# Layer 3 attention: chunks whose sums VectorE takes whole while GpSimd splits keys, and the pieces three chunks apart

### What is the reference?

```python
Qp = Q @ Wq + bq
K1p = K1 @ Wk1 + bk1;  K2p = K2 @ Wk2 + bk2      # 1500 keys each, K1 = K2 = the context
V1p = K1p @ Wv1 + bv1; V2p = K2p @ Wv2 + bv2
K_ = concat(heads(K1p), heads(K2p));  V_ = concat(heads(V1p), heads(V2p))   # 16 heads of 8
scores = einsum('bqd,bkd->bqk', Q_, K_) / sqrt(128)
A = softmax(scores, axis=1)                      # over the 56 queries
out = Q_ + einsum('bqk,bkd->bqd', A, V_)
```

### What does the change do?

The pieces of keys of sets 2 and 3 move from every second to every third step, the first three pieces of values of set 2 move to later steps, and in a chunk at whose step a piece of keys is projected GpSimd does not fold: VectorE sums its 896 values at once. In addition the first subtraction of a piece waits for the second subtraction of the same piece of the set before.

```diff
     def rest_keys(pool, n, i, piece):
 
         pool.wait_ge(rounded[i], PIECES * n + piece + 1)
+        if i == 0 and n > 0:
+            pool.wait_ge(rests[1], PIECES * (n - 1) + piece + 1)
...
-    KEYS_AT = [(), (0, 1, 2), (6, 8, 10), (12, 14, 16)]
-    VALUES_AT = [(), (3, 4, 5), (17, 19, 21), (29, 31, 33)]
+    KEYS_AT = [(), (0, 1, 2), (6, 9, 12), (15, 18, 21)]
+    VALUES_AT = [(), (3, 4, 5), (23, 25, 27), (29, 31, 33)]
...
+    def whole(m):
+
+        return bool(pieces_at(KEYS_AT, m))
+
+    def folds_to(m):
+
+        return sum(not whole(z) for z in range(m + 1))
...
             def total(m):
 
-                v.wait_ge(fold_done, m + 1)
+                if whole(m):
+                    v.wait_ge(exped, m + 1)
+                    v.tensor_reduce(sums[:, m % RING, :], heads(pr[:, m % RING, :]), X, ALU.add).then_inc(sum_done, 1)
+                    return
+                v.wait_ge(fold_done, folds_to(m))
                 v.tensor_reduce(sums[:, m % RING, :], folded[:, m % FOLD_RING, :].rearrange("p (h q) -> p h q", h=HEADS),
                                 X, ALU.add).then_inc(sum_done, 1)
...
-                if FOLD_LAG <= m < TOTAL + FOLD_LAG:
+                if FOLD_LAG <= m < TOTAL + FOLD_LAG and not whole(m - FOLD_LAG):
                     fold(m - FOLD_LAG)
```

### What does the profiler show before the change?

One profiled execution on the slowest core, in us unless ns is written; L12 is line 12 of the kernel. 1 busy time (PEld: TensorE's weight loads), 2 busy tenths in 40 slices (PEclk: granted clock), 3 DMA queues, 4 the chain that ended last, 5 costly groups with the idle time before them and its releaser, 6 DMA issues. The chain is left out here.

```text
span 539.8 us, 10372 instructions; the slowest of 8 cores (537.2 to 539.8 us)
## 1 busy us (share of the span) xinstructions
PE 427.2 (79%) x3929; PEld 276.4 (51%) x3929; DVE 398.6 (74%) x905; ACT 280.2 (52%) x492; POOL 192.1 (36%) x213
## 2 busy tenths in 40 slices
PE   7999999998777877975374899986568778888823
PEld 3556765753234745754373587862455335454311
DVE  2665577987757697995595968746548999999954
ACT  3536245444426877853123589655437675646610
POOL 5228123620002523600031001006407899768800
PEclk9888888888776888996875699995569999999966
DMA  8702710183000152504998009500525460600000
GB/s 222 188 1 55 150 54 2 42 197 102 1 1 1 47 137 47 151 2 132 253 209 182 5 1 171 164 1 0 142 74 137 94 172 1 168 7 2 1 0 5
DMA packets 14397, 44.83 MB, mean 83 GB/s; under 512 B 2554, under 2 KB 2794, under 8 KB 14236
## 3 DMA queue, kind: packets, MB, share of 16 engines
q1 hardware_dynamic: 14348, 44.18, 33.9%
HBM read 25.10 MB, written 0.06 MB: 47 GB/s over the span
## 5 line engine op out<-in xcount | busy, mean ns | idle before, releaser
L2875 ACT ACTIVATE probs<-ps 125x896 f32<-125x896 f32 x48 | 43.9, 914 | 31.9 <-PE ps L2830 31.7
L2950 POOL TENSOR_TENSOR folded<-probs 125x448 f32<-125x448 f32 x48 | 54.4, 1134 | 7.4 <-ACT probs L2875 6.2
L2897 DVE TENSOR_REDUCE top<-ps 125x16 f32<-125x896 f32 x48 | 51.9, 1081 | 3.4 <-PE ps L2814 3.3
L2830 PE MATMUL ps<-own_head,minus_top_T 128*128 128x448 bf16 x96 | 26.4, 357 | 7.5 <-ACT minus_top_T L2867 7.5
L411 ACT ACT_TABLE_LOAD x18 | 23.1, 1283 | 14.5 <-PEq L1687 11.1
L1922 DVE CUSTOM_DVE_ANT_0 parts_region<-ps,side_rows,l2a_row_floor 112x1000 f32<-112x1000 f32 x16 | 20.1, 1258 | 13.8 <-PE ps L1728 13.6
L1846 ACT ACTIVATE l1a_probs_T<-ps 125x448 f32<-125x448 f32 x48 | 23.1, 547 | 13.5 <-PE ps L1743 13.5
L2909 DVE TENSOR_REDUCE sums<-folded 125x16 f32<-125x448 f32 x48 | 29.1, 607 | 0.3 <-POOL folded L2950 0.3
L2814 PEld LDWEIGHTS ps<-q_blocks,k_rows 128*128 128x128 bf16 x384 | 23.5, 98 | 10.5 <-issue 2.0
L2844 PE MATMUL ps<-probs,v_scaled 125*32 125x224 f32 x384 | 27.7, 362 | 1.2 <-POOL v_scaled L2960 1.2
L1452 POOL TENSOR_SCALAR tok_tmp<-scratch 128x500 f32<-128x500 f32 x6 | 3.6, 603 | 67.9 <-ACT scratch L1346 67.9
(11 more groups left out here) (416 smaller groups left out, 1151.1 us busy)
## 6 DMA issues: line engine op xcount, KB each, us to landing
k_rows<-parts_region SPq DMA_DIRECT2D x48, 187.5 KB, 11.4
k_rows<-k_parts SPq DMA_DIRECT2D x48, 187.5 KB, 3.9
side_rows<-in_fside SPq DMA_DIRECT2D x5, 656.2 KB, 19.5
experts<-in_experts SPq DMA_DIRECT2D x8, 384.0 KB, 7.5
parts_region<-in_ctxT SPq DMA_DIRECT2D x4, 750.0 KB, 6.3
side_rows<-in_fside SPq DMA_DIRECT2D x1, 1968.8 KB, 11.2
k_rows<-in_pack_l1a SPq DMA_DIRECT2D x2, 752.0 KB, 14.8
side_rows<-in_ctxT SPq DMA_DIRECT2D x2, 750.0 KB, 7.7
```

The costliest lines, as they stand in the source:

```text
L2830: ins = pe.matmul(heads(pair_of(m)[:, a, :]), minus_T[:, m % SLOTS_S].rearrange("p a n -> p (a n)"), own_head[:, a * HEADS // 2:(a + 1) * ...
L2875: act.activation(pr[:, m % RING, :].rearrange("p (a n) -> p a n", a=2), pair_of(m)[0:CH], ACT.Exp).then_inc(exped, 1)
L2897: v.tensor_reduce(top[:, m % FOLD_RING, :].rearrange("p (a h) -> p a h", a=2), pair_of(m)[0:CH].rearrange("p a (h q) -> p a h q", q=S), X, ...
L2950: pool.tensor_tensor(folded[:, m % FOLD_RING, :].rearrange("p (h q) -> p h q", h=HEADS), z[:, :, 0:S // 2], z[:, :, S // 2:S], ALU.add).th ...
```

### How long did it take before?

| what | us |
|---|---|
| median of 3 executions (lowest to highest) | 541.54 (541.11 to 542.65) |
| the profiled execution: time / span of its slowest core | 541.61 / 539.8 |
| VectorE, first to last `top` reduction of a chunk | 404.7 to 507.9 |
| stretch 435 to 440: busy VectorE / GpSimd / ScalarE / TensorE | 5.00 / 5.00 / 3.66 / 3.99 |
| stretch 465 to 470: busy VectorE / GpSimd / ScalarE / TensorE | 5.00 / 4.42 / 3.11 / 4.39 |
| granted TensorE clock in all stretches from 404 to 515 | 1.00 |

### Faster or slower?

| | before | changed |
|---|---|---|
| median of 15 executions (lowest of each), us | 541.53 (540.79) | 543.54 (541.62) |
| the profiled execution: span of its slowest core, us | 539.8 | 541.1 |
| first to last `top` reduction, us | 103.2 | 105.0 |
| busy GpSimd / VectorE over the span, us | 192.1 / 398.6 | 182.5 / 400.7 |

The account below looks back on a forecast made before the run. GpSimd was taken to bound chunks 6 to 24, nearly level with VectorE after the change. Gains of 5.8 us there and 1 at chunks 0 to 2, less 3 behind chunk 24, gave 3.8: 537.8 us, range 534.2 to 541.0.

Parts of the forecast that it names:

- GpSimd bounds the kernel before while pieces are in work: Attention loop, chunk 6 to 24: GpSimd has no idle time, 5.36 us for two chunks with a piece every two.
- Three chunks, one of them with a piece of keys, at 6.4 us, and the 18 from chunk 6 to 24 at 38.4: Chunk 6 to 24, changed: GpSimd 5.8 and VectorE 5.7 us per three chunks, plus waits; 5.8 us less over 18.
- The dropped fold makes room: Chunk 6 to 24: a fold of 1.13 us leaves GpSimd every third chunk; VectorE pays 0.47 more per whole sum.
- About 3 us come back behind chunk 24: Behind chunk 24: three moved pieces of values cost about 1 us each in the faster loop; 3 us given back.
- About 1 us of gain at chunks 0 to 2, from a GpSimd that was full: Chunks 0 to 2: whole sums add 1.4 us to VectorE, take 3.4 off GpSimd; about 1 us gained.
- GpSimd's added wait, for an older piece, costs nothing: First subtraction of a piece: the added wait costs nothing, as the subtraction it names is far behind.
- The sum reaches the end of the kernel: Tail after the attention: it follows serially, so the whole gain of 3.8 us reaches the kernel's end.
- The strongest way to the other side: VectorE held every chunk as before, nine longer sums cost 4.2 us: about 545.5 us; slower by over 0.3% given 0.09.

### Why was the prediction wrong?

The change took the kernel from 541.5 to 543.5 us, 1.6 us slower by the ratio, where 3.8 us of gain were forecast. The main cause: where the change should have freed the loop, VectorE had become the limit, and a small operation of VectorE was still held up for some 0.9 us in two of every three chunks by GpSimd's running instruction. So the 18 chunks that should have given 5.8 us gave nothing, and the 2.5 us that the displaced pieces of values cost further on were left uncovered. A period of three chunks is 7.41 us, against the 6.4 that were forecast: 5.7 of VectorE's own work (0.47 of it for summing all 896 values where GpSimd does not fold) and 0.93 + 0.81 of holding. With that operation written as a reduction, which was never held, the period fell to 6.25 us and the kernel from 543.5 to 536.8 us.

Between starts of `top`, VectorE's reduction to the largest value of each head, in us ("freed" has the small operation as a reduction, "spacing alone" moves the pieces but folds every chunk, "whole sums alone" drops folds but leaves the pieces in place):

| kernel | chunk 0 to 6 | 6 to 24 | 24 to 47 | sum |
|---|---|---|---|---|
| before | 15.15 | 44.16 | 43.87 | 103.18 |
| changed | 14.39 | 44.27 | 46.35 | 105.01 |
| spacing alone | 15.15 | 42.25 | 46.51 | 103.91 |
| whole sums alone | 14.39 | 43.85 | 43.87 | 102.11 |
| before, freed | 13.43 | 42.27 | 42.88 | 98.58 |
| changed, freed | 14.37 | 38.61 | 44.78 | 97.76 |

- **GpSimd bounds the kernel before while pieces are in work: right in the main.** With the hold taken away GpSimd was still busy for all of a two-chunk period, 5.03 us in place of 5.10. It was not full over all 18 chunks, as forecast, but from 428 to 455 us: 39.2 us busy of the 44.2. The sums for GpSimd were also some 0.3 us too high, 5.36 for two chunks that take 5.10, and 5.8 for three chunks in which it is busy for 5.5: its records overlap by some 0.05 us each, as in the changed kernel one that starts at 432.30 and takes 1.14 us does with the next, which starts at 433.39.
- **Three chunks, one of them with a piece of keys, at 6.4 us, and the 18 from chunk 6 to 24 at 38.4: this step failed.** They took 7.41 and 44.27. VectorE's own work, 5.7 us, was right (5.75 without holds). What was mis-sized is the hold. The prediction left 0.7 us in three chunks for it and for the waits of the other engines together, taking it to shrink as GpSimd gets idle time; the hold alone was 0.93 + 0.81. Without any hold the 18 chunks take 38.61 us, close to the forecast, but partly by luck: the 0.5 us above VectorE's work is then one wait for scores, and no hold is left in it. In the kernel before, holds above the bare 0.13 us add up to 10.1 us between chunks 6 and 24, but taking them away gave 44.16 - 42.27 = 1.9 us only, since VectorE would have waited for GpSimd. In the changed kernel they add up to 9.4 us, and taking them away gave 44.27 - 38.61 = 5.7 us. Holds that cost a fifth of their length while GpSimd was the limit cost three fifths once VectorE was.
- **The dropped fold makes room: wrong in this stretch.** Moving the pieces alone gives a period of 6.94 us with the same two holds; the whole sum on top of it makes 7.41. It lengthened the engine that was the limit and shortened one that was not, 44.27 against 42.25 us.
- **About 3 us come back behind chunk 24: right in size**, 2.48. The pieces of values that moved there fall into a loop with a period of 1.74 us that VectorE sets; spacing alone, with the same values, paid 2.64. A piece costs 1.08 us there: 0.60 in the chunk in which VectorE moves it, and 0.48 in the next, where `low` is held. Not all three left the stretch ahead of chunk 24: VectorE moves the first at 462.06, 0.6 us before the `top` of chunk 24, so its 0.60 counts in the 44.27.
- **About 1 us of gain at chunks 0 to 2, from a GpSimd that was full: right in size**, 0.76, and whole sums alone gave the same, but the reason was another. With three folds gone, the small operation of chunks 4 and 5 took 0.18 and 0.14 us in place of 0.93 and 1.07: the gain is holding that went. With the hold gone from both kernels, the longer sums made the same chunks 0.94 us slower, 13.43 to 14.37.
- **GpSimd's added wait, for an older piece, costs nothing:** not tried alone. Whole sums alone keep it and are no slower than before in any stretch.
- **The sum reaches the end of the kernel: borne out within the noise.** +1.83 us in the attention, +1.6 in the kernel, with an interval from 0.9 to 2.4.
- **The strongest way to the other side** named the hold, as long as before, and nine longer sums, and priced them at +4.2 us with no gain from GpSimd anywhere. Its mechanism is what happened in the middle stretch, where spacing the pieces won 1.9 us and the longer sums took 2.0; the sum was -0.76 + 0.11 + 2.48 = +1.83 us in the attention.

The Trainium skill, "SBUF — State Buffer", section "Who interferes with whom", states that a VectorE instruction with two SBUF inputs contends with a GpSimd instruction that reads SBUF, that `tensor_scalar` can enter a mode that contends too, under conditions on its operands, and that `tensor_reduce` on trn2 never does. The traces agree with all three: 0.94 us as `tensor_tensor` and 0.95 as `tensor_scalar` under a fold, 0.13 as a reduction. The same page of the Trainium skill, section "SBUF: two separate sides", says that whichever starts first keeps the ports for its whole instruction and "the other fully blocks"; the held operation ended with the fold in front of it to within 0.04 us.

### What carries over to other kernels?

Before work is moved from one engine to another, find what the receiving engine is charged for in the stretch where it will be the limit, held time included: a hold that costs little under one bottleneck (1.9 of 10.1 us) can be paid for the most part under the next (5.7 of 9.4). When an operation of 0.13 us shows 0.9, look for what ends with it, and change the form of that one operation first; here this was worth 7.3 us of attention in the changed kernel (543.5 to 536.8 us) and 4.6 in the one before (541.5 to 537.1), while dropping folds, the pieces left in place, was worth 1.1. These are runs for measuring: their low half of the maximum holds a copy of the high half, and a form that computes the true low part as a reduction was not tried. Look also at where the displaced work lands: pieces moved from a slow loop into a fast one cost more there.

### What did the runs show of the hardware?

VectorE counts as busy while it is held, so its busy share says nothing of whether it works: in two chunks of the kernel before it shows 5.10 of 5.10 us, and with the small operation as a reduction the same two chunks take it 3.64 us.

On two of the eight cores of the changed kernel's profiled execution the attention took 106.5 us in place of 105.0, as on one core when only the spacing was changed (105.2 in place of 103.9). There TensorE's granted clock fell to 0.50, the lower of its two levels (1.2 GHz), for between 3 and 4 us, and its matmuls stretched, those of a piece of keys from 1.10 us to 1.83. Core 0 in two stretches, then the same instructions on core 0 and on core 6:

```profile
422.00:427.00 5.00, 4.78 (x34) 1.94 (x30) 3.84 (x8) 2.94 (x6) 3.60 (x6) 0.66 0.22 52
...
423.00:426.00 3.00, 3.00 (x14) 1.50 (x12) 2.39 (x8) 1.33 (x3) 2.71 (x4) 0.50 0.12 34
```

```profile
424.51 1.83 PE L2623 MATMUL ps<-side_rows 128*128 128x500 f32 x2
```

```profile
424.88 1.10 PE L2623 MATMUL ps<-side_rows 128*128 128x500 f32 x2
```

Such a dip is no part of the 1.83 us above, which six of the eight cores show without it. Its cause stays open. TensorE had been idle for 1.51 us until 420.98 on core 0, before the clock fell, but core 6 had the same pause until 422.14 and kept a clock of 1.00.
